# Splitting the first expert's w2 with ScalarE, other places for the table steps, and another order of narrow blocks and gathers

## The diff under test

ScalarE now makes the high part of the first expert's w2 and scales the staged copy in place; GpSimd only subtracts. Two postponed steps of ScalarE and two of VectorE move behind one further chunk of the first blocks. The 19 steps of the tables are done in five chunks of VectorE's loop instead of three. The narrow blocks take expert 7 first and then 0 to 6, with the arithmetic of the tables turned by one place for it. The gathers of a part's higher rows follow those of the next part's lower rows. Left out of the diff are declarations, and the count of split steps that SyncE waits for (three fewer).

```diff
@@ -712,9 +714,10 @@
                     pool.sem_inc(s_ready_13 if k == 1 else s_ready_2, 1)
 
             memory_free(pool)
-            pool.wait_ge(s_first_w[2], 16)
-            split(staged(2, 2), E - 1, 2)
-            pool.sem_inc(s_first_2, 1)
+            pool.wait_ge(s_ehi, 4)
+            pool.tensor_tensor(split_form(w_all[1], E - 1, 2), staged(2, 2), split_form(w_all[0], E - 1, 2), ALU.subtract
+                               ).then_inc(s_first_2, 1)
+            pool.wait_ge(s_first_2, 1)
             load_piece(pool, weights, stage, 2, s_stage)
             second_norm(BLOCKS - 1)
             for k in range(2):
...
@@ -754,8 +757,9 @@
 
             for i in range(PARTS):
                 low_rows(i)
-            for i in range(PARTS):
-                add_high(i)
+                if i >= 1:
+                    add_high(i - 1)
+            add_high(PARTS - 1)
 
 
         @block.tensor
...
@@ -1152,6 +1156,10 @@
                 act.activation(split_form(w_all[0], E - 1, k), staged(k, k), ACT.Copy, scale=W_SCALE).then_inc(s_ehi, 1)
             for n in range(10, 14):
                 step(n, PASSES)
+            act.wait_ge(s_first_w[2], 16)
+            act.activation(split_form(w_all[0], E - 1, 2), staged(2, 2), ACT.Copy, scale=W_SCALE).then_inc(s_ehi, 1)
+            act.wait_ge(s_ehi, 3)
+            act.activation(staged(2, 2), staged(2, 2), ACT.Copy, scale=W_SCALE).then_inc(s_ehi, 1)
             act.activation(scrap[:, :], col(EXP_SCALE), ACT.Silu)
 
             def y_out_wide(b):
...
@@ -1217,9 +1225,9 @@
                         high_wide(b, hc - 1)
                     elif b >= 1:
                         high_wide(b - 1, HC - 1)
-                    if b == 0 and hc == 0:
+                    if b == 0 and hc == 1:
                         step(14, PASSES)
-                    if b == 1 and hc == 1:
+                    if b == 1 and hc == 2:
                         step(19, PASSES)
             for s in range(NARROWS):
                 if s >= Y_LAG + 1:
...
@@ -1549,6 +1557,10 @@
                 if part == 6:
                     dve.tensor_copy(kept["row0"][:, 0:FIRSTS], most_row[:, 1:1 + FIRSTS]).then_inc(s_soon, 1)
 
+            table_at = {0: range(0, 7), 1: range(7, 12), 2: range(12, 14), 3: range(14, 17), 4: range(17, 19)}
+
+            turned_by_one = ((slice(1, E), slice(0, E - 1)), (slice(0, 1), slice(E - 1, E)))
+
             def table(part):
 
                 kinds = ((1, slice(0, WIDES - FIRSTS), wide_end), (2, slice(WIDES - FIRSTS, NU - FIRSTS), narrow_end))
...
@@ -1569,10 +1581,13 @@
                 if part == 6:
                     dve.scalar_tensor_tensor(shift[:, 1, :], wide_end[:, 0:E], float(WIDE), limit[:, 0, :],
                                              ALU.mult, ALU.subtract)
-                    link(dve.scalar_tensor_tensor(limit[:, 1, :], wides, float(WIDE), limit[:, 0, :],
-                                                  ALU.mult, ALU.add))
+                    for to, of in turned_by_one:
+                        dve.tensor_copy(last_row[:, to], next_row[:, of])
+                        last = dve.scalar_tensor_tensor(limit[:, 1, to], wides[:, of], float(WIDE), limit[:, 0, of],
+                                                        ALU.mult, ALU.add)
+                    link(last)
                 if part == 7:
-                    link(dve.tensor_tensor(rest_n, next_row[:, :], limit[:, 1, :], ALU.subtract))
+                    link(dve.tensor_tensor(rest_n, last_row, limit[:, 1, :], ALU.subtract))
                 if part == 8:
                     link(dve.tensor_scalar(narrows, rest_n, 1.0 / P, (P - 1.0) / P - 0.5 + 0.5 / P, ALU.mult, ALU.add))
                 if part == 9:
...
@@ -1606,10 +1621,16 @@
                                                         ALU.subtract, ALU.subtract)
                     link(last)
                 if part == 17:
-                    link(dve.tensor_scalar(row0f, row0f, next_row[0:1, E - 1:E], None, ALU.min))
+                    of_narrow, row0_narrow = (v[:, WIDES - FIRSTS:NU - FIRSTS] for v in (eidf, row0f))
+                    link(dve.tensor_scalar(each[:, 0:NARROWS, 0], of_narrow, 1.0, float(E * REGION), ALU.is_lt, ALU.mult))
+                    link(dve.scalar_tensor_tensor(row0_narrow, each[:, 0:NARROWS, 0], next_row[0:1, E - 2:E - 1],
+                                                  row0_narrow, ALU.add, ALU.min))
                 if part == 18:
-                    dve.tensor_copy(kept["eid"][:, FIRSTS:NU], eidf)
-                    dve.tensor_copy(kept["row0"][:, FIRSTS:NU], row0f).then_inc(s_tables, 1)
+                    of_narrow = eidf[:, WIDES - FIRSTS:NU - FIRSTS]
+                    dve.tensor_copy(kept["row0"][:, FIRSTS:NU], row0f)
+                    link(dve.tensor_scalar(each[:, 0:NARROWS, 0], of_narrow, 1.0, float(E), ALU.is_lt, ALU.mult))
+                    link(dve.scalar_tensor_tensor(of_narrow, of_narrow, -1.0, each[:, 0:NARROWS, 0], ALU.add, ALU.add))
+                    dve.tensor_copy(kept["eid"][:, FIRSTS:NU], eidf).then_inc(s_tables, 1)
 
             for it in range(PASSES):
                 for n in range(SLOTS):
...
@@ -1670,9 +1691,14 @@
                     dve.wait_ge(s_pad, 16 * E)
                     dve.wait_ge(s_fill, 16 * FILLS)
                     dve.tensor_scalar(shift[:, 1, :], shift[:, 1, :], float(FIRSTS * WIDE), None, ALU.add)
-                    link(dve.tensor_scalar(shift[:, 2, :], shift[:, 2, :], float(WIDES * WIDE), None, ALU.add))
+                    for to, of in turned_by_one:
+                        dve.tensor_copy(narrow_first[:, of], narrow_end[:, to])
+                        dve.tensor_copy(limit_n[:, of], limit[:, 1, to])
+                        last = dve.tensor_scalar(shift_n[:, of], shift[:, 2, to], float(WIDES * WIDE), None, ALU.add)
+                    link(last)
                 if i == 1:
-                    link(dve.tensor_tensor(shift[:, 2, :], shift[:, 2, :], shift[:, 1, :], ALU.subtract))
+                    dve.tensor_copy(limit[:, 1, :], limit_n)
+                    link(dve.tensor_tensor(shift[:, 2, :], shift_n, shift[:, 1, :], ALU.subtract))
                     link(dve.tensor_tensor(shift[:, 1, :], shift[:, 1, :], shift[:, 0, :], ALU.subtract))
                 if i in (2, 4):
                     side, l = ((which, 1), (own, 0))[i // 2 - 1]
...
@@ -1715,7 +1741,7 @@
                 if i == 17:
                     dve.tensor_tensor(wide_n, wide_n, in_part(wide_end[0:1, 0:E]), ALU.add)
                     link(dve.scalar_tensor_tensor(narrow_n, narrow_n, float(WIDES - FIRSTS),
-                                                  in_part(narrow_end[0:1, 0:E]), ALU.add, ALU.add))
+                                                  in_part(narrow_first[0:1, :]), ALU.add, ALU.add))
                 if i == 18:
                     link(dve.tensor_tensor(narrow_n, narrow_n, wide_n, ALU.subtract))
                 if i == 19:
...
@@ -1742,15 +1768,14 @@
                     elif b >= 1:
                         low_wide(b - 1, HC - 1)
                     k = b * HC + hc
-                    if k < 2:
-                        step(13 + k, PASSES)
+                    if 1 <= k < 3:
+                        step(12 + k, PASSES)
                     if k == HC:
                         step(18, PASSES)
                     if k == HC + 2:
                         step(20, PASSES)
-                    if HC + 3 <= k < HC + 6:
-                        for part in range((k - HC - 3) * 7, min((k - HC - 2) * 7, 19)):
-                            table(part)
+                    for part in table_at.get(k - HC - 3, ()):
+                        table(part)
                     if b >= COMBINE:
                         combine((b - COMBINE) * HC + hc)
             for s in range(NARROWS):

```

More of the change, by code:

```diff
@@ L241, in scratch @@
             return piece
-        rest_w, full, full_end, wides, rest_n, narrows, ones_e = (scratch(E) for _ in range(7))
+        rest_w, full, full_end, wides, last_row, rest_n, narrows, ones_e = (scratch(E) for _ in range(8))
         limit, wide_end, narrow_end, shift = (kept[name] for name in ("limit", "wide_end", "narrow_end", "shift"))
@@ L395, in layer @@
         y_at, eid, row0 = (kept[name] for name in ("y_at", "eid", "row0"))
+        by_expert = sb("by_expert", [P, 3, E], fp32)
+        narrow_first, limit_n, shift_n = (by_expert[:, n, :] for n in range(3))
         need_f = sb("need_f", [1, 4, PARTS, E], fp32)
@@ L568, in _ @@
                     sp.wait_ge(s_rows, 1)
-                    sp.wait_ge(s_split, 3 * (PIECES + 1))
+                    sp.wait_ge(s_split, 3 * PIECES)
                 if u >= OWN_AT and u - OWN_AT < PARTS:
```

## The computation

```python
x = x + gnn(layernorm(x), adj, Wq, Wk, Wv)     # scores = where(adj.T, q @ k.T, -1e30); softmax; @ v
x = x + ffn(layernorm(x), gate_w, w1, w3, w2)

def ffn(xf, gate_w, w1, w3, w2):
    weights, indices = top_k(xf @ gate_w.T, 2)
    weights = softmax(weights)
    combine = zeros(N, 8).at[arange(N)[:, None], indices].add(weights)
    for e in range(8):                          # H = 768
        h = silu(xf @ w1[e].T) * (xf @ w3[e].T)
        out = out + combine[:, e:e+1] * (h @ w2[e].T)
```

## Baseline

| | |
|---|---|
| median of 3 runs | 1265.83 us (1264.96 to 1266.84) |
| profiled execution, its own time | 1265.29 us |
| profiled execution, span | 1263.4 us |
| TensorE busy | 1191.1 us (94%) |
| VectorE busy | 934.1 us (74%) |
| ScalarE busy | 677.7 us (54%) |
| GpSimd busy | 469.1 us (37%) |

### Its profile

The page is one execution under the profiler, slowest core; times in us unless marked ns, Lnnn a source line. Parts: engine busy times, 40 slices in busy tenths (PEclk is TensorE's granted clock), DMA queues, the critical chain, the costliest instruction groups (busy, mean ns, idle before and its releaser), DMA issues. The chain is left out here.

```text
span 1263.4 us, 29131 instructions
## 1 busy us (share of the span) xinstructions
PE 1191.1 (94%) x10676; PEld 1014.6 (80%) x10676; DVE 934.1 (74%) x1720; ACT 677.7 (54%) x1072; POOL 469.1 (37%) x378
## 2 busy tenths in 40 slices
PE   1899999999999999999999988769999999999995
PEld 1788888888888888888888877658888888866664
DVE  4879999999999999999999998663333553344442
ACT  2746566666666666566666657334434434444552
POOL 3600004203302311330331134879989600560486
PEclk7999999999999999999999999889999999999998
DMA  9601022022121212221220113546657224661478
GB/s 313 225 17 52 9 55 73 27 60 70 44 59 52 61 43 52 70 64 31 69 77 9 36 43 112 134 126 173 173 151 152 68 78 101 121 111 39 76 146 181
DMA packets 159222, 112.27 MB, mean 89 GB/s; under 512 B 70768, under 2 KB 152944, under 8 KB 159088
## 3 DMA queue, kind: packets, MB, share of 16 engines
q1 hardware_dynamic: 133008, 64.92, 20.4%
q0 software_dynamic: 16256, 36.19, 11.7%
q10 hardware_dynamic: 9824, 9.31, 2.2%
HBM read 59.85 MB, written 37.03 MB: 77 GB/s over the span
## 5 line engine op out<-in xcount | busy, mean ns | idle before, releaser
L860 PE MATMUL ps_out<-val_hi,p_hi 128*128 128x257 f16 x1024 | 282.9, 276 | 5.2 <-DVE x_io L1344 4.1
L860 PE MATMUL ps_out<-val_hi,p_lo 128*128 128x257 f16 x1024 | 280.5, 274 | 0.0
L833 PE MATMUL ps_scores<-qT_hi,kT_lo 128*128 128x256 f16 x1024 | 279.3, 273 | 0.0
L833 PE MATMUL ps_scores<-qT_lo,kT_hi 128*128 128x256 f16 x1024 | 279.3, 273 | 0.0
L833 PE MATMUL ps_scores<-qT_hi,kT_hi 128*128 128x256 f16 x1024 | 279.2, 273 | 0.0
L860 PE MATMUL ps_out<-val_lo,p_hi 128*128 128x256 f16 x1024 | 279.1, 273 | 0.0
L1632 DVE SCALAR_TENSOR_TENSOR ps_ab<-act_a,ps_ab 128x256 f32<-128x256 f32 x213 | 91.4, 429 | 244.7 <-ACT act_a L1184 244.0
L1137 ACT ACTIVATE e_sb<-t_sb,scales 128x1024 f32<-128x1024 f32 x128 | 146.9, 1148 | 170.9 <-DVE t_sb L1479 170.8
L939 PE MATMUL ps_ab<-xs_both,w_both 128*128 128x256 f16 x1800 | 224.4, 276 | 4.0 <-DVE w_both L1625 4.0
L621 POOL TENSOR_SCALAR rstd<-mv 128x2 f32<-128x2 f32 x16 | 14.7, 921 | 556.8 <-DVE mv L1357 556.8
L1184 ACT ACTIVATE act_a<-ps_ab 128x256 f32<-128x256 f32 x213 | 81.6, 383 | 228.5 <-PE ps_ab L939 184.1
(11 more groups left out here) (231 smaller groups left out, 1849.2 us busy)
## 6 DMA issues: line engine op xcount, KB each, us to landing
stage<-in_w_t POOLq DMA_DIRECT2D x24, 768.0 KB, 5.4
stage<-in_adj SPq DMA_DIRECT2D x64, 256.0 KB, 2.8
ys_d<-zero SPq DMA_DIRECT2D x7, 1152.0 KB, 11.7
ys_d<-y_sb ACTq DMA_DIRECT2D x25, 256.0 KB, 3.0
t_sb<-in_x SPq DMA_DIRECT2D x8, 512.0 KB, 8.1
x_io<-in_x SPq DMA_DIRECT2D x16, 256.0 KB, 3.5
x_d<-x_io SPq DMA_DIRECT2D x16, 256.0 KB, 2.2
ys_d<-y_sb ACTq DMA_DIRECT2D x21, 128.0 KB, 2.5
```

The source lines that it names most:

```text
L833: last = pe.matmul(ps_s[n % 2][:, s, :], kT[a][:, c, kt * P:(kt + 1) * P], q_t[w][:, r, c, :], start=(i == 0), stop=(i == len(terms) - 1))
L860: last = pe.matmul(ps_o[q][:, 0:width], (p_hi, p_lo)[a][:, slot, s * QB + q * P:s * QB + (q + 1) * P], val[w][:, kt, 0:width], start=(g == ...
```

## Forecast, written ahead of the run

It took TensorE's idling at the handover and GpSimd's gather queue at the end as what matters: 1265.8 us less 8 at the handover and 5 at the end gives 1253 us, range 1246 to 1261.

## Timing with the edit

Change in run time: +0.2%.

The changed kernel takes 1267.87 us (median of 20 runs, 1265.43 to 1271.63); the kernel before, beside it, 1265.30 us. The ratio is 1.002 (interval 1.0014 to 1.0026): slower by 0.2%, or 2.6 us. The forecast was 1253 us.

The account below looks back on a forecast made before the run.

Parts of the forecast that it names:

- First weights 2.5 us: Handover: with one of three split operations left on GpSimd, VectorE begins and ends the first expert's weights sooner, about 2.5 us.
- postponed steps 3 us: Handover: the postponed steps on ScalarE and VectorE no longer hold up the first products, perhaps 3 us.
- Five chunks for the tables give back 3.5 us: Handover: products of the blocks get between five table chunks on VectorE, giving back half of the longest stall, 3.5 us.
- Sum about 9 us, of which I count 8: Handover from attention to experts: weights 2.5, postponed steps 3 and table chunks 3.5 us together, counted as 8 us.
- Four gathers remain behind the last used block; I count 5 us of the 6: End: GpSimd's queue sets the end by some 6 us; gathers in turns leave four behind the last block, gaining 5.
- The way to the other side: End: last lower gate moves from 1190 to about 1241 us, 12 gathers behind; 1271 us without handover gain; slower: chance 0.06.

## Review

### Why the prediction was wrong

The forecast was 1253 us, 8 us less from the handover to the experts and 5 us less at the end. The kernel takes 1267.9 us against 1265.3. The main cause: at the handover 9.6 us are gained by the second wide block and none is left at the third, because the tables on VectorE now run for longer beside GpSimd's split of the next weights and have got more instructions (18.6 us in sum instead of 12.7); and the end loses 2.3 us, because 12 gathers stand behind a gate that opens only at 1239 us.

**First weights 2.5 us, postponed steps 3 us.** The prediction let VectorE begin sooner on the first expert's weights, since ScalarE takes over most of GpSimd's split, and took later steps off the way of the first products. Right in direction, and for the weights near in size. Counted from the end of the attention, they were ready 2.9 us earlier: VectorE's two instructions began 1.7 us earlier and were 1.3 us shorter. The first block's result came 7.3 us earlier (28.0 instead of 35.3 us), where the two terms give 5.5.

**Five chunks for the tables give back 3.5 us.** Right in direction: with three chunks put back in the changed kernel the third block came 3.5 us later, and the time was 1270.9 us, with 1264.1 for the kernel before beside it. That the size agrees is partly luck: it was measured on tables that had grown and that met more of GpSimd's split, neither of which the estimate knew.

**"Sum about 9 us, of which I count 8".** Here the step failed. 9.6 us were gained at the second block and 0.0 at the third. Two terms were left out of the sum.
- The tables were priced as a fixed load that is only cut differently. They are not: a tiny instruction of VectorE takes up to 3.1 us while an instruction of GpSimd holds what both need. The row that the prediction read for their cost, two tiny products in 3.00 us in the kernel before, was already such a wait: with GpSimd held back the same pair took 0.52 us. In the kernel before, GpSimd began its split of the second piece at 832.38 us, when VectorE had done 14 of the 19 parts. After the change everything ahead of it was quicker, it began at 829.39, and found only 12 done. With GpSimd held until the tables were done, their instructions took 7.3 us in sum, the third block came 11.8 us earlier, and the kernel took 1263.2 us; this is more than the 8 us forecast for the handover, but the later split gave 6.6 us of it back.
- The new order of narrow blocks adds six instructions to the tables, three of them at the end, where GpSimd splits. I read the diff for what it did at the end and did not count them. With ScalarE's share of the split, the later steps and the five chunks alone, without those instructions, the third block came 3.1 us earlier than with the whole change or before, and the kernel took 1262.2 us against 1265.1. With the new order of narrow blocks and gathers alone, and the tables in three chunks, they cost 5.8 us at the third block, and the kernel took 1273.2 us. That in five chunks they cost 3.1 is why the parts do not add up: 3 us less and 8 us more give 5, the whole change gives 2.6.

Part of what the waits cost is the clock behind them, which the prediction did not price either: behind waits of 3.2 and 4.0 us a group of 12 products took 2.53 and 2.76 us instead of 1.47, at a granted clock of 0.71 on average from 836 to 846 us and 0.77 from 846 to 856.

**"Four gathers remain behind the last used block; I count 5 us of the 6".** Wrong, and it could be seen in the profile before. There GpSimd issued the last part's four gathers from 1250.65 us on, and ScalarE's queue the last store but two at 1247.54:

```profile
1250.65 1.54 POOL L751 DMA_INDIRECT x_rest<-ys_d,y_at  x1 [0.30 <-issue]
```

```profile
1247.54 0.33 ACTq L1180 DMA_DIRECT2D ys_d<-y_sb  x1
```

With the changed kernel and only eight gathers behind the last lower part, the last higher part waited for a block stored at 1248.09 us, also the last store but two, and began at 1251.06, 3.0 us behind it. In the kernel before the distance was 3.1 us. If the block that was needed there is the one in the same place, which no trace shows, the old order was already where the last used block allows. The 6 us stand in no row: between the last store (1253.48) and the last gather (1256.19) lay 2.7 us. The last two stores (1251.67 and 1253.48) were not waited for, since the part's gathers had begun before them, and four gathers and the landing have to follow the last used block in any order. With eight gathers behind the gate the end took 134.2 us from the first narrow store, in the kernel before 134.6.

**The way to the other side** was named: the handover gives nothing, and the last lower part opens near 1241 us instead of 1190, with 12 gathers behind it, a span of 1269 us and a time of 1271. It came: nothing left at the third block, the gate at 1238.87 us, 20.6 us of idle time ahead of it, 12 gathers, a span of 1266.3 us. It got a chance of 0.06, while its gate and its queue were written beside it. (That the gate moves because experts 5 and 6 come last was an argument from the tables; the trace shows when it opened, not for which rows.) Letting the higher rows of the last part but one go ahead took the loss at the end away, 1265.4 us.

What stays open: which of ScalarE's share and of the later steps gave how much of the 7.3 us was not taken apart. That the two kernels agree at the third block to 0.1 us is a coincidence of terms of 9.6 us, not a bound.

### What to carry to other kernels

When work is moved off one engine ahead of a stretch, ask which later instructions now overlap that did not before: a tiny VectorE instruction on SBUF data beside a long GpSimd one can take until that one ends (up to 3.1 us here instead of 0.2 to 0.5), and a chain of them can pay at several links. Where a tiny instruction takes microseconds in the old profile, look for what it waits beside before taking that as its price. In a queue that waits in order, put a request whose gate opens late behind all that are open sooner; count what stands behind the last gate, not what is in the queue. A gap between two engines' last instructions is a gain only as far as the second does not need the first one's output.

### What the runs showed of the hardware

- A `SCALAR_TENSOR_TENSOR` on 1 x 21 fp32 elements took 3.14 us beside a GpSimd subtraction of 3.09 us, and 0.24 us without it. A `CAST` of 1 x 43 elements took 2.18 us beside a GpSimd instruction and 0.17 us without. Products from PSUM beside the same GpSimd instructions kept their 0.43 us.
- A gather of 128 rows with an indirect DMA occupied GpSimd's queue for 1.84 us each in every run, whether 12 or 32 of them stood in a row.
- Behind waits of TensorE of 3.2 and 4.0 us, 12 products of 256 columns took 2.53 and 2.76 us, with a granted clock of 0.71 and 0.77 on average in the 10 us stretches that hold them, and 1.47 us at a granted clock of 1.00.
